# Exponents for two tiles at a time with an eight-tile normalizer, and sigmoid rounding on VectorE alone with an output rounded in place

**Trace summary.** One profiled execution on the slowest core, in us unless ns is written; L12 is line 12 of the kernel. 1 busy time (PEld: TensorE's weight loads), 2 busy tenths in 40 slices (PEclk: granted clock), 3 DMA queues, 4 the chain that ended last, 5 costly groups with the idle time before them and its releaser, 6 DMA issues. The chain is left out here.

```text
span 1738.3 us, 33626 instructions; the slowest of 8 cores (1727.9 to 1738.3 us)
## 1 busy us (share of the span) xinstructions
PE 1420.7 (82%) x13271; PEld 1065.9 (61%) x13271; DVE 972.1 (56%) x1861; ACT 858.6 (49%) x1494; POOL 668.0 (38%) x632
## 2 busy tenths in 40 slices
PE   5599995999999999997999998698831857485685
PEld 3356664788888888885676666586621534253363
DVE  6648886232133033113788888695887745573463
ACT  6533334454454355344887877235864522352261
POOL 4157775445242143141332332652520400280471
PEclk9879998999999999998999999799865868698897
DMA  6100002000000000000000000000112411000000
GB/s 174 48 25 26 25 25 80 0 1 1 0 1 1 1 1 1 1 1 19 21 16 19 20 16 2 1 1 37 73 35 74 123 38 33 13 2 13 13 2 24
DMA packets 40880, 43.74 MB, mean 25 GB/s; under 512 B 16614, under 2 KB 31764, under 8 KB 39956
## 3 DMA queue, kind: packets, MB, share of 16 engines
q1 hardware_dynamic: 39428, 41.22, 8.0%
q10 hardware_dynamic: 1296, 0.37, 0.1%
HBM read 34.25 MB, written 5.24 MB: 23 GB/s over the span
## 5 line engine op out<-in xcount | busy, mean ns | idle before, releaser
L988 DVE TENSOR_TENSOR early_w<-A,early_s 128x512 f32<-128x512 f32 x16 | 11.1, 691 | 327.6 <-PE A L894 327.6
L818 POOL TENSOR_TENSOR l0f_hid_lo<-l0f_value,l0f_hid_hi 128x512 fp32r<-128x512 f32 x64 | 85.5, 1347 | 208.6 <-ACT l0f_hid_hi L935 206.1
L1735 POOL TENSOR_TENSOR l1x_kx<-l1x_kT,l1x_head_of 128x512 f32<-128x512 f32 x64 | 66.6, 1040 | 187.5 <-PE A L1905 147.9
L823 POOL TENSOR_TENSOR l0f_mid_lo<-l0f_value,l0f_mid_hi 128x512 fp32r<-128x512 f32 x64 | 82.5, 1290 | 78.2 <-ACT l0f_mid_hi L942 78.2
L1766 DVE TENSOR_REDUCE l1x_top<-A 128x16 f32<-128x1024 f32 x64 | 78.2, 1221 | 34.6 <-PE A L1905 34.6
L704 PEld LDWEIGHTS B<-vd,memory_cT 64*64 64x64 f32 x2048 | 73.1, 136 | 26.6 <-issue 20.9
L704 PE MATMUL B<-vd,memory_cT 64*64 64x68 f32 x2048 | 74.4, 222 | 13.7 <-DVE memory_cT L574 13.7
L1972 PE MATMUL B<-l1x_vd,l1x_pT 128*64 128x54 f32 x2048 | 73.2, 224 | 10.8 <-ACT l1x_vd L1848 10.2
L1863 ACT ACTIVATE l1x_prob<-l1x_prob,l1x_scale 128x1024 f32<-128x1024 f32 x64 | 73.5, 1149 | 14.8 <-DVE l1x_prob L1771 13.1
L532 POOL TENSOR_TENSOR memory_qx<-xnT,head 128x512 f32<-128x512 f32 x64 | 67.1, 1050 | 34.5 <-PE A L692 34.5
L1771 DVE TENSOR_TENSOR l1x_prob<-A,l1x_top 128x1024 f32<-128x1024 f32 x64 | 78.3, 1224 | 2.2
(11 more groups left out here) (523 smaller groups left out, 4311.5 us busy)
## 6 DMA issues: line engine op xcount, KB each, us to landing
l1f_spill<-l1f_work SPq DMA_DIRECT2D x6, 768.0 KB, 3.3
X<-in_x SPq DMA_DIRECT2D x16, 256.0 KB, 10.3
gates_ctxT<-in_ctxT SPq DMA_DIRECT2D x4, 1024.0 KB, 6.8
memory_ctxT<-in_ctxT SPq DMA_DIRECT2D x64, 64.0 KB, 1.9
l1x_ctxT<-in_ctxT SPq DMA_DIRECT2D x16, 256.0 KB
l1f_after_x<-l1f_spill SPq DMA_DIRECT2D x4, 768.0 KB, 6.9
early_h<-in_l0f_h SPq DMA_DIRECT2D x2, 1024.0 KB, 7.5
l1f_after_low<-l1f_spill SPq DMA_DIRECT2D x2, 768.0 KB, 7.5
```

The lines of the kernel that those rows point to most:

```text
L818: pool.tensor_tensor(hid[j][LO][:, o], value[j][:, o], plain(hid[j][HI][:, o]), ALU.subtract)\
L823: pool.tensor_tensor(mid[j][LO][:, o], value[j][:, o], plain(mid[j][HI][:, o]), ALU.subtract)\
L1735: pool.tensor_tensor(kx[t % 2][:], k[:, :, None, :].broadcast_to([P, 2, E, S]), head_of_4[:, None, :, None].broadcast_to([P, 2, E, S]), AL ...
```

**Old kernel.**

| | us |
|---|---|
| median of three runs | 1744.03 (1744.01 to 1807.81) |
| the profiled execution: its time, its span | 1740.06, 1738.3 |
| memory stage, 96 to 276: PE, DVE, ACT, POOL busy | 163.76, 135.47, 68.78, 126.80 |
| granted TensorE clock from 96 to 276 | 0.97 |
| GpSimd's rounding (L2338), 8 times | 50.1, 6257 ns each |
| first start of it, last start of it | 1198.4, 1276.7 |

**Task.**

```python
# first attention, per head h of 8, width 16, over each sequence of 64
log_D = where(lower_triangle, cum[q] - cum[k] + ig[k], -inf)
D = exp(log_D - max_log_D)
C = (q @ k.T) / sqrt(16) * D
normalizer = maximum(abs(sum(C)), exp(-max_log_D))
h = (C / (normalizer + 1e-6)) @ v
out = (h - mean(h)) / sqrt(var(h) + 1e-5) * norm_w

# second feed-forward; act_qdq rounds to a scale from the maximum over the whole tensor
x = act_qdq(x)
up, gate = act_qdq(x @ w_up.T), act_qdq(x @ w_gate.T)
sig = clip(round(sigmoid(gate) * 65536), 0, 65535) / 65536
o = act_qdq(act_qdq(gate * sig) * up)
y = o @ w_down.T
```

**Modification.** In the memory stage `lines` makes both exponent banks at once, for a pair of tiles. The score product is split in four row groups of 32, each in its own bank, so that every tile uses all four banks, and spread queries have half the width in three buffers. Context is loaded for four tiles at a time. The normalizer covers eight tiles (four in the last two groups), with the absolute value and two of the squares on ScalarE. In the feed-forward VectorE rounds the sigmoids of both chunks. The products of the two own chunks stay in buffers of their own; at the end ScalarE rounds and VectorE unrounds them in four pieces, and the contraction and the update follow by piece.

```diff
-                def weigh(it, j):
-                    dve.wait_ge(mixed, done(it, j, 2))
-                    first = j % 2 * 2
-                                      s_banks[:, first:first + 2, 0:4 * S], in_half(decay[j][:]), ALU.mult)\
+                def weigh(t):
+                    dve.wait_ge(scored, t + 1)
+                    dve.wait_ge(exped, t + 1)
+                    need(dve, mixed, t - 1)
+                    dve.tensor_tensor(by_row(cT[t % 2][:].rearrange("p h q -> p (h q)")),
+                                      s_banks[:, :, 0:2 * S], by_row(decay[t % 4][:]), ALU.mult).then_inc(weighed, 1)
...
+                def step(u):
+                    when(u, weigh)
+                    when(u - 2, reduce)
+                    group_at(u, 1, floor)
+                    group_at(u, 3, variance)
+                    group_at(u, 5, refine)
+                    quad_at(u, 8, add)
+                    quad_at(u, 9, measure)
...
+                def power_of(n, w, tiles):
+                    act.activation(power[:, w], den[:, w], ACT.Square, scale=float(np.sqrt(1e-5))).then_inc(powered, 1)
...
+                    act.activation(square[:, w], root[:, w], ACT.Square).then_inc(squared, 1)
...
-                def lines(it, j):
-                    pe.wait_ge(exped, done(it, j, 2))
-                    pe.matmul(z[j % 2], cover[:], repeat_heads(eye_bf[:], H), start=True, stop=False)
-                    pe.wait_ge(lined, it + 1)
+                def lines(p):
+                    pe.wait_ge(lined, p // 2 + 1)
+                    need(pe, exped, 2 * p)
+                    for j in range(2):
+                        pe.matmul(z[j], cover[:], repeat_heads(eye_bf[:], H), start=True, stop=False)
+                    g, first = p // 2, p % 2 * 2
+                    for n, (keys, queries) in enumerate(zip(m.lines_k, spread_q[g % 2])):
+                        for j in range(2):
+                            rows = slice((first + j) * 32, (first + j) * 32 + 32)
+                            last = pe.matmul(z[j], keys[rows, g * P:g * P + P],
+                                             queries[rows].rearrange("p h q -> p (h q)"), start=False, stop=(n == 1))
...
-                    pe.wait_ge(weighed, done(it, j, 2))
-                    for r in range(2):
-                        rows = slice(r * S, r * S + S)
-                            last = pe.matmul(s_banks[c, j % 2 * 2 + r, 0:4 * S], ctxT[j][rows, c],
+                    need(pe, weighed, t)
+                    for r in range(4):
+                        rows = slice(r * 32, r * 32 + 32)
+                            last = pe.matmul(s_banks[c, r, 0:2 * S], ctxT[g % 2][rows, t % FOUR, c],
...
+                    when(u, scores)
+                    when(u - 1, mix)
+                    if u % 2:
+                        when((u + 3) // 2, lines, NT // 2)
...
-                for it in range(NCH // 2):
-                    pool.wait_ge(siged[0], past(it + 1))
-                    pool.tensor_scalar(sigq[0], sig[0], 65536.0, 65535.0, ALU.mult, ALU.min).then_inc(sig_rounded[0], 1)
...
                 def round_sigmoid(it, j):
-                    if j == 0:
-                        return
                     dve.wait_ge(siged[j], past(it + 1))
...
-                def multiply(it, j):
-                    c = it * 4 + j
-                    dve.wait_ge(rounded_o, done(it, j, 4))
-                    dve.tensor_tensor(prod4[j], chunk_of(gateq, c), chunk_of(upq, c), ALU.mult).then_inc(producted, 1)
+                def unround(n):
+                    dve.wait_ge(rounded_o, n + 1)
+                    dve.tensor_scalar(piece_of(oq, n), piece_of(oq, n), -ROUND, None, ALU.add).then_inc(unrounded_o, 1)
...
+                for n in range(PIECES):
+                    act.activation(piece_of(oq, n), piece_of(own_product, n), ACT.Identity, scale=col(O_F), bias=rnd[:])\
+                       .then_inc(rounded_o, 1)
```

More of the change, by code:

```diff
@@ L488, in gated_memory @@
     with Stage(nc, "memory") as st:
+        FOUR, AFTER = 4, 12
+        groups = [(n, n + 8) for n in range(0, NT - 8, 8)] + [(NT - 8, NT - 4), (NT - 4, NT)]
+        head2, halved = st.sb("head2", [P, 2]), st.sem("halved")
         cover, eye_bf = st.sb("cover", [P, P], BF16), st.sb("eye_bf", [P, S], BF16)
-        qx, ctxT = st.two("qx", [P, 2, 4, S]), [st.sb(f"ctxT{j}", [P, P]) for j in range(4)]
+        qx, ctxT = [st.sb(f"qx{j}", [P, 2, 2, S]) for j in range(3)], st.two("ctxT", [P, FOUR, P])
         spread_q = [[st.sb(f"spread_q{j}_{part}", [P, H, S], F32R) for part in ("hi", "lo")] for j in range(2)]
-        ctx_in = [st.sem(f"ctx_in{j}") for j in range(4)]
         decay = [st.sb(f"decay{j}", [P, CH]) for j in range(4)]
@@ L496, in gated_memory @@
         ssq, sums = st.sb("ssq", [P, NT, H]), st.sb("sums", [P, NT, H])
[L497 to L505, removed]
+        den, power, var, root, square, error = (st.sb(n, [P, 8 * H]) for n in (
+            "den", "power", "var", "root", "square", "error"))
+        ctx_in = [st.sem(f"ctx_in{j}") for j in range(2)]
+        (ready, spread, lined, z_made, scored, exped, weighed, mixed, kept, reduced, floored, powered, var_made, capped,
+         logged, rooted, squared, erred, refined, scaled, weighted, added) = (st.sem(n) for n in (
+             "ready", "spread", "lined", "z_made", "scored", "exped", "weighed", "mixed", "kept", "reduced", "floored",
+             "powered", "var_made", "capped", "logged", "rooted", "squared", "erred", "refined", "scaled", "weighted",
+             "added"))
         z = [m.B[0][:, j * CH:j * CH + CH] for j in range(2)]
@@ L509, in gated_memory, with need, when, group_at @@
         out = [m.B[1][:, j * CH:j * CH + H * (W + 1)].rearrange("p (h w) -> p h w", h=H) for j in range(2)]
-        quad = lambda x, it: x[:, bass.ds(it * 4, 4), :]
-        flat4 = lambda x: x.rearrange("p t h -> p (t h)")
+        four = lambda g: slice(g * FOUR, g * FOUR + FOUR)
+        def need(eng, sem, n):
+            if n > 0:
+                eng.wait_ge(sem, n)
+        def when(unit, work, units=NT):
+            if 0 <= unit < units:
+                work(unit)
+        def group_at(u, lag, work):
+            for n, (first, end) in enumerate(groups):
+                if u == end + lag:
+                    work(n, slice(0, (end - first) * H), slice(first, end))
+        def quad_at(u, lag, work):
+            for n, (first, end) in enumerate(groups):
+                for k, tile in enumerate(range(first, end, FOUR)):
+                    if u == end + lag + 2 * k:
+                        work(tile // FOUR, n, k)
+        def each_step(step):
+            for u in range(-FOUR, NT + AFTER):
+                step(u)
         with nc.Block() as block:
@@ L515, in _ @@
             def _(sp):
[L516 to L523, removed]
+                for g in range(NT // FOUR):
+                    need(sp, scored, (g - 1) * FOUR)
+                    sp.dma_start(ctxT[g % 2][:], d["ctxT"][:, four(g)]).then_inc(ctx_in[g % 2], 16)
                 m.early.load_l0f_middle(sp, d)
@@ L536, in line, with spread_x @@
[L536 to L541, removed]
+                def spread_x(t):
+                    need(pool, scored, t - 2)
+                    pool.tensor_tensor(qx[t % 3][:], m.xnT[:, t, :].rearrange("p (b q) -> p b q", b=2)[:, :, None, :]
+                                       .broadcast_to([P, 2, 2, S]),
+                                       head2[:, None, :, None].broadcast_to([P, 2, 2, S]), ALU.mult).then_inc(spread, 1)
@@ L542, in line @@
+                def line(g):
+                    need(pool, z_made, 2 * (g - 1))
+                    for spread_part, part in zip(spread_q[g % 2], m.lines_q):
+                        last = pool.tensor_tensor(spread_part[:], repeat_heads(part[:, g * S:g * S + S].bitcast(F32), H),
                                                   spread_heads(m.head_row[:], S), ALU.mult)
                     last.then_inc(lined, 1)
[L545 to L564, removed]
+                def scale(g, n, k):
+                    heads = m.xnT[:, four(g), :].rearrange("p t (h w) -> p (t h) w", h=H)
+                    pool.wait_ge(refined, n + 1)
+                    pool.tensor_tensor(heads, heads, spread_heads(root[:, k * FOUR * H:(k + 1) * FOUR * H], W), ALU.mult)\
+                        .then_inc(scaled, 1)
@@ new lines, in weight @@
+                def weight(g, n, k):
+                    pool.wait_ge(scaled, g + 1)
+                    pool.tensor_tensor(m.xnT[:, four(g), :], m.xnT[:, four(g), :], repeat_heads(m.norm_w[:], FOUR), ALU.mult)\
+                        .then_inc(weighted, 1)
+                line(0)
+                pool.wait_ge(halved, 1)
+                def step(u):
+                    when(u + 2, spread_x)
+                    if u % FOUR == 1:
+                        when((u + 7) // FOUR, line, NT // FOUR)
+                    quad_at(u, 6, scale)
+                    quad_at(u, 7, weight)
```

(159 more changed lines are left out.)

79 lines of the change are left out of this document (8 added, 71 removed).

**Predicted.** TensorE was taken to bound the memory stage and ScalarE to pace the changed feed-forward loop. Net 28 us from the memory stage and 17 from the feed-forward make 45: 1744 less 45 is 1699 us, range 1681 to 1718.

**After the run.** The edit saved 3.5% of the run time.

The kernel became faster: 1681.63 us against 1744.02 us, a ratio of 0.9645 with a 95% interval of 0.9623 to 0.9667, so 58 to 66 us. The forecast was 1699 us in a range from 1681 to 1718; the time lies at the range's low edge. The two profiled executions differ by 57.5 us (1740.06 and 1682.55).

What follows compares the result with a forecast made beforehand.

Steps and rivals of the forecast that it cites:

- Exponents: Memory stage: exponents for two tiles together take 1.3 us per pair instead of 1.96, saving 21 us over 64 tiles.
- Waits: Memory stage: the lighter normalizer on VectorE gives back 12 of the 13.2 us that the mix waits for the decay product.
- Scores in a single set of banks: Memory stage: scores wait for the decay product of the tile just before, 0.15 us every second tile, 5 us lost.
- Feed-forward loop: Without GpSimd's rounding ScalarE paces a pair at about 10 us against 11.2: 8 us over eight pairs, 3 at loop's end.
- The end of the feed-forward: After the last scale: contraction begins about 5 us earlier in quarter pieces, last update half as long, 6 us saved.
- scores and decay product in lockstep: Memory stage rival: VectorE's add, measure and normalizer steps each stop TensorE, 32 us more in 16 groups, time 1759 us.

**Why the prediction was right in direction and range, and 17 us short.**

**The main cause.** The memory stage gave 36.4 us of the 58.0 by which the profiled spans differ, and most of that needed two of the change's parts together. TensorE's exponents for two tiles side by side, 1.20 us for a pair where one tile took 0.98, lower TensorE's own time per tile from 2.5 us to 2.1. The eight-tile normalizer with fewer steps on VectorE ends the waits of TensorE for the decay product, 13.7 us on core 0. On cores whose granted clock was 1.00 but for what the waits did to it, and with the scores in their old form, the loop over tiles took 159.2 us with the normalizer alone and 180.5 with the exponents alone, where the kernel before took 174.2; with both it took 134.8, and with the new scores as well, in the kernel after, 136.7. So the normalizer alone brings 15 us, and the exponents bring nothing without it and 24 with it. With the exponents alone the waits for the decay product grew to 27.0 us, and TensorE ran below its full rate besides: from 110 to 200 us its granted clock was 0.87 on average, where the kernel before had 1.00.

**Exponents, forecast 21 us.** The forecast was that exponents for two tiles at once save 0.33 us per tile. Right in mechanism and nearly in size: it was 0.38, and with exponents tile by tile again the finished kernel's memory stage took 18 to 23 us more on cores at full clock.

**Waits, forecast 12 of 13.2 us.** The forecast was that a lighter normalizer on VectorE gives TensorE's waits back. All went, except one of 0.9 us at the start. What the sum missed is that this term carried the first: a faster TensorE meets the normalizer's steps earlier, and without the second part the 21 us were lost, the loop taking 6.3 us more than in the kernel before. The forecast added the two as if they were independent. With both in the change the sum came out near, and that was luck in so far as for the exponents alone it would have been wrong.

**Scores in a single set of banks, forecast 5 us lost.** This step failed in its size: the forecast had the scores wait for the decay product in every second tile. They waited 0.9 us in all on core 0, since the mix of 1.1 us before them covers the decay product of 0.69. Putting wide scores and alternating banks back took 1.9 us off the tile loop, so that the whole new form cost some 2 us. The 3 us that were not lost, the 3 that the exponents brought above their forecast and the 1 of waits are about 7 of the 8 by which the stage was underrated.

**Feed-forward loop, forecast 11 us.** It gave 18.6. The forecast was that GpSimd's rounding holds up VectorE, and that without it ScalarE sets the pace. That VectorE is held up is shown: when GpSimd was made to round unrelated data into an unread buffer, the loop took 107.0 us and not 86.7. It is not shown to be the whole of the old loop's loss, for in the kernel before VectorE also waited 3.93 us in every second pair for GpSimd's result, and no run takes the two apart. The size failed in ScalarE's pace: I took about 10 us for a pair, from the lengths of its five instructions. Those lengths overlap. Starts are what counts: the sigmoids start 4.60 us apart, 9.2 for a pair, and in each half of a pair VectorE and TensorE wait 0.24 and 0.20 us for ScalarE. Eight pairs at 11.2 less 9.2 are 16 us, and 2.6 lie at the loop's ends, where the forecast had 3. It had also taken 8 us for eight pairs where its own 10 and 11.2 give 9.6.
The Trainium skill, in "SBUF — State Buffer", section "SBUF: two separate sides", says that VectorE and GpSimd lock a shared pair of ports for a whole instruction, and that a VectorE instruction with two SBUF inputs is held up by a GpSimd instruction that reads SBUF. The trace agrees that it is held up, with 5.25 us beside a GpSimd instruction of 5.37 and 1.74 without. It does not agree on the whole instruction, as far as GpSimd's recorded spans, which are rough, can tell: the product ended 0.31 us after GpSimd's instruction, sooner than its own 1.74 us would allow.

**The end of the feed-forward, forecast 6 us.** It gave 6.2: the contraction starts 4.5 us after the last maximum and not 9.4. This is read from the two traces alone; no run undid it.

**The rest.** The code behind the change took 4 us more in the profiled cores (391.5 against 387.4; the cores' ranges are 388.3 to 393.1 and 387.2 to 390.8), which no run explains. The rival that the forecast named, scores and decay product in lockstep so that each longer step of VectorE stops TensorE, came near only in a kernel that was not the one predicted: with the old normalizer behind the new scores, TensorE waited 24.5 us and the loop took 178.0.

**What to carry to other kernels.**

When two engines have nearly the same load, a gain on one is worth only what the other lets through: price the parts of a change together, and ask of each part what it would bring alone. Cost a pipelined engine by the distance of its starts, not by the lengths of its instructions. Before a helper engine is given work, look at what its work does to the neighbour that shares its memory access, even if nobody waits for the result.

**What the runs showed of the hardware that was not expected.**

- Four of the old normalizer's five chained operations, on 128x32 elements, took 0.92 to 0.98 us each beside GpSimd's work (154 to 158 us, with the exponents alone), and the same four 0.18 to 0.19 at 280 us in the same trace, when GpSimd was idle. That is five times as long, where the product of 128x1536 elements took three times as long.
- On the chips of the experiments, cores in twos stood at a flat granted clock of 0.81 during the memory stage, neither 0.50 nor 1.00 of full speed, while others with the same program had 1.00; with the wide scores the stage took 164 to 165 us on one kind and 151 to 152 on the other. The Trainium skill, in "TensorE: Matmul & The Clock Gate", section "Seeing it yourself", tells of a state of 13/16 that takes a whole die; the level agrees (0.81), but here cores 4 and 5 had it and cores 6 and 7 of the same die did not.
- Two longer waits were paid for again: after one of 2.60 us (exponents alone) and one of 2.87 us (old normalizer) the granted clock went from 1.00 to 0.50, that is from 2.4 to 1.2 GHz, and was 0.50 through a stretch of 4 us behind each. After waits of 1.03 and 1.14 us in the kernel before it stayed at 1.00. The kernel with the exponents alone, around its wait from 156.9 to 159.5 us (stretch, length, busy time and count of PE, PEld, DVE, ACT and POOL, clock, DMA share, GB/s):

```profile
157.00:159.50 2.50, 0.01 (x1) 0.01 (x1) 2.46 (x8) 0.94 (x3) 2.50 (x4) 1.00 0.37 108
163.00:167.00 4.00, 4.00 (x62) 3.28 (x58) 2.06 (x4) 1.42 (x5) 3.05 (x3) 0.50 0.00 0
```
